# Closing a big cross-attention's output tile by tile over its last two heads, with four slots for its folded weights

## The chip, the cores and the metric

The kernel runs on one core of a Trainium2 chip. The metric is the device time of one execution in microseconds (us); the number given for a kernel is the median of several runs. TensorE (PE in the rows, its weight loads PEld) does the matrix products, VectorE is DVE, ScalarE is ACT, GpSimd is POOL, and SP is the engine that issues most of the DMAs.

## What is computed

The reference is a tower of twelve residual blocks over a hidden state `x` of 8 batches by 64 tokens by 512 columns. Four layers each have a cross-attention (x0 to x3), a self-attention (a0 to a3) and a feed-forward block (f0 to f3):

```python
x = x + _L0_xattn_ref(_layernorm(x), ctx_512, Wq, w_kc_q, w_kc_kv, W_qr, W_kr, Wo)
x = x + _L0_attn_ref(_layernorm(x), ...)
x = x + _L0_ffn_ref(_layernorm(x), ...)
...                                        # layers 1, 2, 3 alike
```

The cross-attentions of layers 0, 1 and 3 are "big": 16 heads, 1024 context rows of width 128. Their last steps are what the change touches:

```python
ctx_c = einsum('bhsl,bld->bhsd', attn, kv_rope)       # mixed context, width 128 for each head
ctx_lat = einsum('bhsd,hkd->bshk', ctx_c, w_kc_kv)    # per head: up to K = 128
out = ctx_lat.reshape(b, s, H * K) @ Wo.T             # 16 heads to 512 columns
```

## The kernel before, in words

**Layout.** The 512 token rows stand as four token tiles of 128 (`TT` = 4). All of `x` stays in SBUF. Each engine has its own hand-written program, and semaphores tie the programs together; an engine's instructions run in the order in which the code issues them. Products are made at high precision by splitting each operand in a high and a low part and adding three products: high times high, low times high, high times low.

**The output phase of a big cross-attention** (`latent_xattn` on TensorE, from L971) works head by head. For head h:

- `out_weights(h)` on TensorE (L973) multiplies the two raw weights of the head, `w_kc_kv` and `Wo`, which lie in `wo_head[h % 4]` (columns of `wq_pair`), into one folded 128x512 weight in PSUM bank `h % 4`. It waits until the raw weights have landed and, from head 4 on, until the bank is free (`w2_lo`).
- ScalarE copies the bank to the high part `w2_hi` (`copy`, L1570; `out_weights` from L1715), and VectorE writes the rest to the low part `w2_lo` (L2381) and counts the semaphore `w2_lo`. There are two slots of each, chosen by `h % 2`. ScalarE's copy of head h therefore waits for `xout_done`, that is, until the products of head h - 2 are over.
- `out(h)` on TensorE (L981) waits for `w2_lo`, then makes 12 products of 128x512: for each of the three parts, the four token tiles in turn. Token tile t is summed in the PSUM bank `acc[t]` (banks 4 to 7) over all heads. The mixed context of the heads is in `qc_hi` (in the tile `kv_r`) and `qc_lo` (in `kvT_r`).

TensorE's order is: w(2), out(0), w(3), out(1), ... w(15), out(13), out(14), out(15), where w(h) stands for `out_weights(h)`; w(0) and w(1) come earlier, among the last steps of the mixing. Only the last four products, the third part of head 15, close the four sums; the first three of them count `acc_ready`, the fourth counts `xout_done`.

**What waits for it.** VectorE's `residual` (from L2212) waits for each closed tile t, adds `acc[t]` to `x` (L2223) and takes the statistics of the tile before it (L2192); the last add is followed by the statistics of tiles 2 and 3. Then `norm` aggregates (L2201), computes the reciprocal roots in some ten small steps, and writes the normalised tiles `xn` (L2206). TensorE transposes these (L757) for the next block, here always a self-attention, and ScalarE and VectorE split the transposes into parts (L1570, L2245) before the first product of the block (L772).

**Beside it.** In x1 and x3 ScalarE also passes over 9 and 8 chunks of feed-forward weights (L1766, tiles `wstat`, two slots) to get sums of their absolute values or squares. Chunk n stands in ScalarE's queue right behind the copy of `w2_hi` of head n + 3, and waits for a DMA of about 1 MB that GpSimd issues (L2860) once the chunk before the last is done. In x3 TensorE adds these sums up across partitions in one small product (L1014) between out(14) and out(15), in bank 2.

SP reloads `wo_head[h % 4]` for head h (320 KB, L638) when w(h - 4) is done. The self-attention's first weights are fetched and split ahead, in ScalarE's iterations 9 to 13 (`roped_high`, `query_weights`, `key_weights`, `output_weights`).

Of the kernel before, what the change touches and what calls it, by code (L numbers as in the profile page):

```python
# [17 lines left out]
F32 = mybir.dt.float32  # L18
# [3 lines left out]
ALU = mybir.AluOpType  # L22
# [7 lines left out]
TT = T // P  # L30
KT = D // P
H = 16
# [163 lines left out]
def program(nc, io):  # L196
    with ExitStack() as ctx:
# [5 lines left out]
        def sem(name):  # L203
            if name not in sems:
                sems[name] = ctx.enter_context(nc.semaphore(name))
            return sems[name]
# [4 lines left out]
        acc = bank[4:8]  # L211
# [56 lines left out]
        def carve_r(cols):  # L268
            at[0] += cols
            assert at[0] <= ARENA, at[0]  # L270
            return arena_r[:, at[0] - cols:at[0]]
# [32 lines left out]


        at[0] = slot_at[0]
        w2_hi, w2_lo = [[carve_r(512) for _ in range(2)] for _ in range(2)]

        at[0] = slot_at[1]
        raw = [carve(1024) for _ in range(3)]  # L310
# [435 lines left out]
        def _(pe):  # L746
# [176 lines left out]
            def latent_xattn(st):  # L923
# [45 lines left out]
                def out_weights(h):  # L969
                    pe.wait_ge(sem(f"wo_head_in{h % 4}"), 16 * (4 * xi + h // 4 + 1))  # L970
                    if h >= 4:  # L971
                        pe.wait_ge(sem("w2_lo"), h0 + h - 3)
                    pe.matmul(bank[h % 4][:, :], wo_head[h % 4][:, 0:P], wo_head[h % 4][:, P:640], start=True, stop=True  # L973
                              ).then_inc(sem("w2_ready"), 1)

                def out(h):
                    pe.wait_ge(sem("w2_lo"), h0 + h + 1)
                    for n, (a, w) in enumerate(((qc_hi, w2_hi), (qc_lo, w2_hi), (qc_hi, w2_lo))):
                        closing = h == H - 1 and n == 2
                        for t in range(TT):  # L980
                            m = pe.matmul(acc[t][:, :], a[:, t, h // 2, :, :, h % 2].rearrange("p b s -> p (b s)"), w[h % 2], start=h == n == 0,  # L981
                                          stop=closing)
                            if closing and t < TT - 1:
                                m.then_inc(sem("acc_ready"), 1)
                    m.then_inc(sem("xout_done"), 1)

                if xi:
                    pe.wait_ge(sem("x_added"), TT * STAGES.index(st))
# [17 lines left out]
                    if st == "x0" and m % 8 in (4, 5) and m // 8 < B - 1:  # L1006
                        turn_context(m // 8 + 1, m % 8 - 4)
                pe.wait_ge(sem("ctx_lo"), g0 + GROUPS)
                for h in range(H):
                    if h + 2 < H:  # L1010
                        out_weights(h + 2)
                    elif h == H - 1 and st == "x3":
                        pe.wait_ge(sem("wstat_done"), stats_before("f3"))
                        pe.matmul(bank[2][:, 0:8], ones, wpart[:, 0:8], start=True, stop=True  # L1014
                                  ).then_inc(sem("wtotal_ready"), 1)
                    out(h)

            def roped(st):

# [548 lines left out]
        def _(act):  # L1568
# [117 lines left out]
            def latent_xattn(st):  # L1686
# [28 lines left out]

                def out_weights(h):
                    act.wait_ge(sem("w2_ready"), h0 + h + 1)
                    if h >= 2:
                        act.wait_ge(sem("xout_done"), h0 + h - 1)
                    elif h == 0:  # L1720
                        act.wait_ge(sem("mixed"), g0 + 28)
                        if xi == 0:
                            act.wait_ge(sem("kvx_out0"), 16 * (B // 2))
                    copy(w2_hi[h % 2], bank[h % 4][:, :], "w2_hi")

                rotated(st) if st == "x1" else folded(st)
                for m in range(1, STEPS + 4):
# [428 lines left out]
        def _(dve):  # L2156
# [199 lines left out]
            def latent_xattn(st):  # L2356
# [21 lines left out]

                def out_weights(h):
                    dve.wait_ge(sem("w2_hi"), h0 + h + 1)  # L2380
                    dve.tensor_tensor(w2_lo[h % 2], bank[h % 4][:, :], w2_hi[h % 2].bitcast(F32), ALU.subtract  # L2381
                                      ).then_inc(sem("w2_lo"), 1)

                rotated(st) if st == "x1" else folded(st)
# [872 lines left out]
```

## Time and profile before

| | |
|---|---|
| median of 3 runs | 2588.14 us (2586.73 to 2590.43) |
| the profiled execution | 2584.59 us, span 2582.8 us |
| busy over the span | PE 2341.6 us (91%), DVE 1597.1 us (62%), ACT 1136.7 us (44%), POOL 1072.3 us (42%) |
| output phase of x0 | 342.4 to 399.5 us of the span |
| output phase of x1 | 1157.6 to 1214.8 us |
| output phase of x3 | 2222.6 to 2282.0 us |

Times in the rows are microseconds from the start of the span. In a timeline row the first number is the start, the second the time from the start of the first to the end of the last of the instructions merged in it, then engine, line, operation, output and inputs, and how many there are; in square brackets stands how long the engine was idle before it and what it waited for. The granted clock of TensorE (PEclk) is a share of full speed: 1.00 is 2.4 GHz, 0.50 is 1.2 GHz. One product of 128x512 after another starts every 0.23 us at full clock.

### The profile page before, as it was taken

How to read it: one execution, taken by the hardware profiler on the slowest of the kernel's cores; microseconds unless marked ns; L12 is line 12 of the kernel's file. 1: busy time of each engine (PE TensorE's matmuls, PEld its weight loads, DVE VectorE, ACT ScalarE, POOL GpSimd, SP SyncE). 2: the span in 40 equal slices, each digit the busy share in tenths (PEclk: the TensorE clock that was granted, in tenths of full speed). 3: DMA queues.
4: the chain of work that ended last, by engine and by line, in shares of the span. 5: the costliest groups of instructions: out<-in, count | busy, mean ns of one | idle time of the engine just before them, and what ended most of it. 6: DMA issues, size and time to landing. Idle time of an engine off the chain costs nothing. (4 is left out here: it accounts for less than half of the span.)

```text
span 2582.8 us, 35285 instructions
## 1 busy us (share of the span) xinstructions
PE 2341.6 (91%) x13163; PEld 1952.7 (76%) x13173; DVE 1597.1 (62%) x2601; ACT 1136.7 (44%) x2046; POOL 1072.3 (42%) x846
## 2 busy tenths in 40 slices
PE   7999998998989999998899687799579999988986
PEld 6899976886876779986788466688258999767872
DVE  5677736564226777763787666444744777347776
ACT  3566632443333356654344353344124666523432
POOL 2455513442436755541454229474001555224430
PEclk9999999999999999999899798899779999989997
DMA  7422221211324222115233342121042221513320
GB/s 262 164 91 82 96 63 46 66 57 51 94 74 161 79 75 82 66 42 193 73 118 99 113 126 85 59 86 62 1 162 103 80 69 50 181 59 95 100 69 17
DMA packets 85853, 235.62 MB, mean 91 GB/s; under 512 B 8788, under 2 KB 26196, under 8 KB 77377
## 3 DMA queue, kind: packets, MB, share of 16 engines
q1 hardware_dynamic: 75472, 186.82, 21.8%
q0 software_dynamic: 10224, 46.69, 5.3%
q8 instruction: 101, 1.65, 0.3%
q14 instruction: 56, 0.45, 0.1%
HBM read 211.43 MB, written 22.05 MB: 90 GB/s over the span
## 5 line engine op out<-in xcount | busy, mean ns | idle before, releaser
L2850 POOL TENSOR_TENSOR arena<-arena 128x1024 f32<-128x1024 f32 x192 | 363.8, 1895 | 513.5 <-DVE arena L2261 513.5
L772 PE MATMUL bank<-arena_r 128*128 128x256 f32 (+1 forms) x2731 | 443.7, 307 | 4.4 <-POOL arena_r L2914 2.5
L772 PEld LDWEIGHTS bank<-arena_r 128*128 128x128 f32 x2731 | 365.8, 189 | 24.4 <-issue 4.9
L1570 ACT ACTIVATE arena_r<-bank 128x512 fp32r<-128x512 f32 x446 | 262.7, 594 | 221.9 <-PE bank L939 169.5
L2364 DVE TENSOR_TENSOR arena_r<-bank,arena_r 128x512 fp32r<-128x512 f32 x384 | 263.4, 686 | 38.4 <-ACT arena_r L1570 37.8
L1570 ACT ACTIVATE arena<-banks 128x512 f32<-128x512 f32 (+1 forms) x261 | 148.3, 569 | 256.0 <-PE banks L772 78.6
L772 PE MATMUL banks<-arena_r,kv_r 128*128 128x512 f32 x768 | 256.1, 414 | 1.3 <-DVE arena L2317 1.3
L772 PE MATMUL banks<-arena_r 128*128 128x512 f32 (+1 forms) x917 | 237.3, 397 | 13.7 <-DVE xnT_r L2245 5.7
L1588 ACT ACTIVATE arena<-banks,arena 128x1024 f32<-128x1024 f32 x192 | 214.4, 1117 | 77.2 <-DVE arena L2257 75.9
L2257 DVE TENSOR_REDUCE arena<-banks 128x1 f32<-128x1024 f32 x192 | 234.5, 1221 | 2.6 <-PE banks L772 1.0
L939 PE MATMUL bank<-const,arena 128*128 128x128 f32 x1536 | 229.6, 272 | 5.1 <-DVE kvT_r L2252 2.4
L772 PEld LDWEIGHTS banks<-arena_r 128*128 128x128 f32 x917 | 172.0, 193 | 52.5 <-DVE xnT_r L2245 7.1
L939 PEld LDWEIGHTS bank<-const,arena 128*128 128x128 f32 x1536 | 182.5, 140 | 33.5 <-issue 5.6
L2418 DVE TENSOR_TENSOR arena<-banks,const 32x512 f32<-32x512 f32 (+2 forms) x212 | 145.7, 687 | 78.4 <-PE banks L772 73.8
L772 PE MATMUL banks<-arena_r,kvT_r 128*128 128x512 f32 x504 | 184.9, 396 | 0.6 <-POOL kvT_r L2914 0.6
L1570 ACT ACTIVATE arena_r<-banks 128x512 fp32r<-128x512 f32 x146 | 86.0, 597 | 208.0 <-PE banks L757 83.9
L1139 PE MATMUL bank<-arena_r 128*128 128x512 f32 x576 | 147.6, 405 | 7.8 <-DVE arena_r L2464 5.7
L772 PEld LDWEIGHTS banks<-arena_r,kv_r 128*128 128x128 f32 x768 | 130.5, 189 | 19.0 <-DVE arena L2317 2.2
L2534 DVE TENSOR_REDUCE soft<-banks 128x4 f32<-128x512 f32 x80 | 55.1, 688 | 128.3 <-PE banks L1335 86.3
L1139 PEld LDWEIGHTS bank<-arena_r 128*128 128x128 f32 x576 | 106.4, 192 | 30.3 <-DVE arena_r L2464 7.4
L2914 POOL TENSOR_TENSOR arena_r<-wo,arena_r 128x512 fp32r<-128x512 f32 x48 | 69.4, 1445 | 138.4 <-ACT arena_r L1570 138.4
L981 PE MATMUL bank<-arena_r,kv_r 128*128 128x512 f32 x384 | 120.0, 437 | 1.6 <-DVE arena_r L2381 1.6
(311 smaller groups left out, 4436.0 us busy)
## 6 DMA issues: line engine op xcount, KB each, us to landing
arena_r<-kvx SPq DMA_DIRECT2D x32, 1024.0 KB, 5.0
kvx<-arena_r SPq DMA_DIRECT2D x8, 2048.0 KB, 6.4
wo<-in_o_a SPq DMA_DIRECT2D x64, 256.0 KB, 2.6
wq_pair<-in_o_x SPq DMA_DIRECT2D x48, 320.0 KB, 4.1
wq<-in_q_a SPq DMA_DIRECT2D x48, 256.0 KB, 2.7
wq_pair<-in_q_x SPq DMA_DIRECT2D x16, 704.0 KB, 4.0
wq_pair<-in_q_x SPq DMA_DIRECT2D x8, 1216.0 KB, 5.5
arena<-in_q_x SPq DMA_DIRECT2D x8, 1216.0 KB, 5.6
```

What stands on the lines that cost most here:

```text
L772: m = pe.matmul(out, w, a, start=start and n == 0, stop=stop and n == len(parts) - 1)
L939: m = pe.transpose(out[:, j * P:(j + 1) * P], probs[n % 4][:, (4 * half + j) * P:(4 * half + j + 1) * P], ident)
L981: m = pe.matmul(acc[t][:, :], a[:, t, h // 2, :, :, h % 2].rearrange("p b s -> p (b s)"), w[h % 2], start=h == n == 0, stop=closing)
L1139: m = pe.matmul(acc[t], parts[n][0][:, t * P:(t + 1) * P], parts[n][1], start=h == n == 0, stop=last and n == 2)
L1570: act.activation(out, in_, ACT.Copy).then_inc(sem(name), 1)
L1588: act.activation(probs[n % 4], two_banks(n % 2), ACT.Exp, bias=xneg[n % 4], accum_out=xsum[n % 4]).then_inc(sem("exp_done_x"), 1)
L2257: dve.tensor_reduce(xneg[n % 4], two_banks(n % 2), AX.XY, ALU.max, negate=True).then_inc(sem("xmax_done"), 1)
L2364: dve.tensor_tensor(pT_lo[g % 2][to], bank[4 + u % 2][:, :].rearrange("p (j c) -> p j c", j=4), pT_hi[g % 2][to].bitcast(F32), ALU.subtrac ...
L2418: return dve.tensor_tensor(out[to, :].rearrange("p (b s) -> p b s", b=B), product[rows, :].rearrange("p (b s) -> p b s", b=B), spread(tabl ...
L2534: then(dve.tensor_reduce(most, masked, AX.X, ALU.max))
L2850: pool.tensor_tensor(probs[n % 4], probs[n % 4], xinv[n % 4].broadcast_to([P, LK]), ALU.mult).then_inc(sem("normed_x"), 1)
L2914: pool.tensor_tensor(lo, slot, hi.bitcast(F32), ALU.subtract).then_inc(sem(name + "_lo"), 1)
```

## The change

- The folded weights get four slots instead of two, chosen by `h % 4`. ScalarE's copy of head h waits for the products of head h - 4 instead of h - 2, and only from head 4 on. The slots now cover the whole first context slot (4096 columns), which the last batches no longer use.
- TensorE issues w(h) one head earlier: w(2), w(3), out(0), w(4), out(1), ... w(15), out(12), out(13).
- Heads 14 and 15 are computed together, token tile by token tile (`last_outs`): for tile 0 the three products of head 14 and the three of head 15, then for tile 1, and so on. Each tile is closed by its sixth product. `xout_done` is counted twice in tile 3, so its sum is the same as before.
- In x3 the small product of the sums moves ahead of these, between out(13) and the last two heads, and waits for `w2_lo` of head 14 too, since bank 2 is that head's.

The number of instructions is the same on each engine, and so is their order on ScalarE, VectorE, GpSimd and SP.

```diff
-        w2_hi, w2_lo = [[carve_r(512) for _ in range(2)] for _ in range(2)]
+        w2_hi, w2_lo = [[carve_r(512) for _ in range(4)] for _ in range(2)]
...
                 def out(h):
                     pe.wait_ge(sem("w2_lo"), h0 + h + 1)
-                    for n, (a, w) in enumerate(((qc_hi, w2_hi), (qc_lo, w2_hi), (qc_hi, w2_lo))):
-                        closing = h == H - 1 and n == 2
+                    for n, (a, w) in enumerate(out_parts):
                         for t in range(TT):
-                            m = pe.matmul(acc[t][:, :], a[:, t, h // 2, :, :, h % 2].rearrange("p b s -> p (b s)"), w[h % 2], start=h == n == 0,
-                                          stop=closing)
-                            if closing and t < TT - 1:
+                            m = out_part(t, h, a, w, start=h == n == 0)
+                    m.then_inc(sem("xout_done"), 1)
+
+                def last_outs():
+
+                    pe.wait_ge(sem("w2_lo"), h0 + H)
+                    for t in range(TT):
+                        for h in (H - 2, H - 1):
+                            for n, (a, w) in enumerate(out_parts):
+                                m = out_part(t, h, a, w, stop=h == H - 1 and n == 2)
+                            if t == TT - 1:
+                                m.then_inc(sem("xout_done"), 1)
+                            elif h == H - 1:
                                 m.then_inc(sem("acc_ready"), 1)
-                    m.then_inc(sem("xout_done"), 1)
...
-                for h in range(H):
-                    if h + 2 < H:
-                        out_weights(h + 2)
-                    elif h == H - 1 and st == "x3":
-                        pe.wait_ge(sem("wstat_done"), stats_before("f3"))
-                        pe.matmul(bank[2][:, 0:8], ones, wpart[:, 0:8], start=True, stop=True
-                                  ).then_inc(sem("wtotal_ready"), 1)
+                out_weights(2)
+                for h in range(H - 2):
+                    if h + 3 < H:
+                        out_weights(h + 3)
                     out(h)
+                if st == "x3":
+                    pe.wait_ge(sem("w2_lo"), h0 + H - 1)
+                    pe.wait_ge(sem("wstat_done"), stats_before("f3"))
+                    pe.matmul(bank[2][:, 0:8], ones, wpart[:, 0:8], start=True, stop=True
+                              ).then_inc(sem("wtotal_ready"), 1)
+                last_outs()
...
                 def out_weights(h):
                     act.wait_ge(sem("w2_ready"), h0 + h + 1)
-                    if h >= 2:
-                        act.wait_ge(sem("xout_done"), h0 + h - 1)
+                    if h >= 4:
+                        act.wait_ge(sem("xout_done"), h0 + h - 3)
...
-                    copy(w2_hi[h % 2], bank[h % 4][:, :], "w2_hi")
+                    copy(w2_hi[h % 4], bank[h % 4][:, :], "w2_hi")
```

TensorE in x0, before: the 12 products of head 15. The number behind `bank` is the token tile's bank (4 to 7).

```order
L981 MATMUL bank4<-arena_r,kv_r 128x512 [waits w2_lo]
L981 MATMUL bank5<-arena_r,kv_r 128x512
L981 MATMUL bank6<-arena_r,kv_r 128x512
L981 MATMUL bank7<-arena_r,kv_r 128x512
L981 MATMUL bank4<-arena_r,kvT_r 128x512
L981 MATMUL bank5<-arena_r,kvT_r 128x512
L981 MATMUL bank6<-arena_r,kvT_r 128x512
L981 MATMUL bank7<-arena_r,kvT_r 128x512
L981 MATMUL bank4<-arena_r,kv_r 128x512
L981 MATMUL bank5<-arena_r,kv_r 128x512
L981 MATMUL bank6<-arena_r,kv_r 128x512
L981 MATMUL bank7<-arena_r,kv_r 128x512
```

TensorE in x0, after: the last products of heads 14 and 15, the first two tiles of four.

```order
L977 MATMUL bank4<-arena_r,kv_r 128x512 [waits w2_lo]
L977 MATMUL bank4<-arena_r,kvT_r 128x512
L977 MATMUL bank4<-arena_r,kv_r 128x512 x2
L977 MATMUL bank4<-arena_r,kvT_r 128x512
L977 MATMUL bank4<-arena_r,kv_r 128x512
L977 MATMUL bank5<-arena_r,kv_r 128x512
L977 MATMUL bank5<-arena_r,kvT_r 128x512
L977 MATMUL bank5<-arena_r,kv_r 128x512 x2
L977 MATMUL bank5<-arena_r,kvT_r 128x512
L977 MATMUL bank5<-arena_r,kv_r 128x512
```

The sum of tile 0 (bank 4) was closed by the fourth product from the end, and is now closed by the nineteenth from the end.

TensorE at the start of x0's output phase, before (w(2), out(0), w(3), out(1), w(4)):

```order
L973 MATMUL banks<-wq_pair 128x512 [waits wo_head_in2,ctx_lo]
L981 MATMUL bank<-arena_r,kv_r 128x512 [waits w2_lo]
L981 MATMUL bank<-arena_r,kv_r 128x512 x3
L981 MATMUL bank<-arena_r,kvT_r 128x512 x4
L981 MATMUL bank<-arena_r,kv_r 128x512 x4
L973 MATMUL banks<-wq_pair 128x512 [waits wo_head_in3]
```

The same place after (w(2), w(3), out(0), w(4)):

```order
L973 MATMUL banks<-wq_pair 128x512 [waits wo_head_in2,ctx_lo]
L973 MATMUL banks<-wq_pair 128x512 [waits wo_head_in3]
L977 MATMUL bank<-arena_r,kv_r 128x512 [waits w2_lo]
L977 MATMUL bank<-arena_r,kv_r 128x512 x3
L977 MATMUL bank<-arena_r,kvT_r 128x512 x4
L977 MATMUL bank<-arena_r,kv_r 128x512 x4
L973 MATMUL banks<-wq_pair 128x512 [waits w2_lo,wo_head_in0]
```

Each folded weight is made one head earlier, from w(3) on.

ScalarE at the start of x3's output phase, after (copies of heads 2 and 3, chunk 0, copy of head 4, chunk 1); before, the first row read `[waits xout_done,w2_ready] x2`:

```order
L1587 ACTIVATE arena_r<-banks 128x512 [waits w2_ready] x2
L1783 ACTIVATE arena,wpart<-arena 128x2048 [waits wstat_in1]
L1587 ACTIVATE arena_r<-banks 128x512 [waits xout_done,w2_ready]
L1783 ACTIVATE arena,wpart<-arena 128x2048 [waits wstat_in0]
L1587 ACTIVATE arena_r<-banks 128x512 [waits xout_done,w2_ready]
```

The order of the copies and chunks is as it was; only what the copies wait for has changed.

## Rows read from the trace of the kernel before

**Rows 1.** Waits of TensorE over the span: us in total, times, longest.

```profile
PE banks L757 <- DVE xn L2206: 57.5, 7, 16.6
```

**Rows 2.** Timeline of the end of x0: TensorE's last products, VectorE behind them.

```profile
398.39 1.10 PE L981 MATMUL bank<-arena_r,kv_r 128*128 128x512 f32 x4
...
398.82 1.29 DVE L2223 TENSOR_TENSOR x<-bank,x 128x512 f32<-128x512 f32 x2 [3.52 <-PE bank L981]
...
401.82 0.68 DVE L2223 TENSOR_TENSOR x<-bank,x 128x512 f32<-128x512 f32 x1
402.41 1.28 DVE L2192 BATCH_NORM_STATS2 stat<-x 128x6 f32<-128x512 f32 x2
403.60 0.36 DVE L2201 BATCH_NORM_AGGREGATE mv<-stat 128x2 f32<-128x6 f32 x4
...
406.78 3.67 PE L757 MATMUL banks<-const,xn 128*128 128x128 f32 x16 [7.29 <-DVE xn L2206]
```

**Rows 3.** Timelines of the ends of x1 and x3: last products, and the aggregate.

```profile
1213.72 1.10 PE L981 MATMUL bank<-arena_r,kv_r 128*128 128x512 f32 x4
...
1218.93 0.36 DVE L2201 BATCH_NORM_AGGREGATE mv<-stat 128x2 f32<-128x6 f32 x4
...
2280.93 1.10 PE L981 MATMUL bank<-arena_r,kv_r 128*128 128x512 f32 x4
...
2286.22 0.36 DVE L2201 BATCH_NORM_AGGREGATE mv<-stat 128x2 f32<-128x6 f32 x4
```

**Rows 4.** Timeline of the end of a0, whose head 15 goes tile by tile.

```profile
627.21 3.67 PE L757 MATMUL banks<-const,xn 128*128 128x128 f32 x16 [6.01 <-DVE xn L2206]
```

**Rows 5.** Timeline of TensorE where the output phases start, and w(3), w(4) of x0.

```profile
342.38 1.13 PE L973 MATMUL banks<-wq_pair 128*128 128x512 f32 x2 [0.94 <-DVE kvT_r L2376]
...
346.14 1.02 PE L973 MATMUL banks<-wq_pair 128*128 128x512 f32 x2
...
349.80 1.02 PE L973 MATMUL banks<-wq_pair 128*128 128x512 f32 x2
...
1157.56 1.12 PE L973 MATMUL banks<-wq_pair 128*128 128x512 f32 x2 [0.94 <-DVE kvT_r L2376]
...
2222.57 1.12 PE L973 MATMUL banks<-wq_pair 128*128 128x512 f32 x2 [0.94 <-DVE kvT_r L2376]
```

**Rows 6.** Timeline inside x3's output phase: a chunk, the low part behind it, out(9), L1014.

```profile
2254.06 1.91 ACT L1766 ACTIVATE arena<-arena 128x2048 f32<-128x2048 f32 x1 [4.67 <-DMA arena<-in_w_f]
...
2256.58 0.69 DVE L2381 TENSOR_TENSOR arena_r<-banks,arena_r 128x512 fp32r<-128x512 f32 x1 [6.47 <-ACT arena_r L1570]
...
2257.33 1.21 PE L981 MATMUL bank<-arena_r,kv_r 128*128 128x512 f32 x4 [0.69 <-DVE arena_r L2381]
...
2278.84 0.28 PE L1014 MATMUL banks<-wpart,const 128*128 128x8 f32 x2
```

**Rows 7.** DMA issues in x3's output phase: count, KB each, median us to landing.

```profile
arena<-in_w_f POOLq DMA_DIRECT2D x8, 1024.0 KB, 6.5
wq_pair<-in_o_x SPq DMA_DIRECT2D x11, 320.0 KB, 5.5
```

**Rows 8.** Stretches: us, PE, PEld, DVE, ACT, POOL busy (instructions), PEclk, DMA share, GB/s.

```profile
411.00:414.00 3.00, 2.13 (x9) 1.78 (x10) 0.69 (x1) 0.09 (x1) 0.00 (x0) 0.98 0.00 0
...
2294.00:2297.00 3.00, 2.52 (x6) 2.03 (x7) 0.43 (x1) 0.00 (x0) 0.00 (x0) 0.50 0.00 0
...
1533.00:1536.00 3.00, 1.60 (x8) 1.60 (x9) 2.56 (x8) 1.38 (x3) 0.44 (x1) 0.69 0.91 272
```

**Rows 9.** Timelines: transposes after f1 and in x3, and products of a1 at both clocks.

```profile
1534.40 1.97 PE L757 MATMUL banks<-const,xn 128*128 128x128 f32 x8 [4.44 <-DVE xn L2206]
...
1908.64 2.38 PE L757 MATMUL banks<-const,xn 128*128 128x128 f32 x16
...
1229.07 1.68 PE L772 MATMUL banks<-arena_r 128*128 128x256 f32 x8
...
1232.48 1.12 PE L772 MATMUL banks<-arena_r 128*128 128x256 f32 x8
```

**Rows 10.** The chain of work that ended last, at the start of a3: start us, us.

```profile
2294.48 7.75 PE banks L772 x24
2302.23 2.77 PE bank L772 x12
```

More of the change, by code:

```diff
@@ L974, in out_weights, with out_part @@
                               ).then_inc(sem("w2_ready"), 1)
+                def out_part(t, h, a, w, start=False, stop=False):
+                    return pe.matmul(acc[t][:, :], a[:, t, h // 2, :, :, h % 2].rearrange("p b s -> p (b s)"), w[h % 4],
+                                     start=start, stop=stop)
+                out_parts = ((qc_hi, w2_hi), (qc_lo, w2_hi), (qc_hi, w2_lo))
                 def out(h):
                     pe.wait_ge(sem("w2_lo"), h0 + h + 1)
-                    for n, (a, w) in enumerate(((qc_hi, w2_hi), (qc_lo, w2_hi), (qc_hi, w2_lo))):
-                        closing = h == H - 1 and n == 2
+                    for n, (a, w) in enumerate(out_parts):
                         for t in range(TT):
-                            m = pe.matmul(acc[t][:, :], a[:, t, h // 2, :, :, h % 2].rearrange("p b s -> p (b s)"), w[h % 2], start=h == n == 0,
-                                          stop=closing)
-                            if closing and t < TT - 1:
+                            m = out_part(t, h, a, w, start=h == n == 0)
[9 more added lines that the diff above has]
+                            elif h == H - 1:
                                 m.then_inc(sem("acc_ready"), 1)
-                    m.then_inc(sem("xout_done"), 1)
                 if xi:
@@ L2380, in out_weights @@
                     dve.wait_ge(sem("w2_hi"), h0 + h + 1)
-                    dve.tensor_tensor(w2_lo[h % 2], bank[h % 4][:, :], w2_hi[h % 2].bitcast(F32), ALU.subtract
+                    dve.tensor_tensor(w2_lo[h % 4], bank[h % 4][:, :], w2_hi[h % 4].bitcast(F32), ALU.subtract
                                       ).then_inc(sem("w2_lo"), 1)
```

## The prediction

> **What bounds the kernel now.** The waits of TensorE come first, since it is busy 91% of the span. Its largest entry is the wait of the transposes for the normalised tiles `xn`, 57.5 us in 7 waits [rows 1]: at the end of a block nothing else is left to do, and the chain runs through VectorE. Three of the waits follow the big cross-attentions. The timeline of x0's end shows one: the last four products start at 398.39 and end at 399.49, the first add starts at 398.82, the last at 401.82, the aggregate at 403.60, and the transposes at 406.78 after 7.29 us without a product [rows 2]. VectorE is never idle in between: eight steps of about 0.60 us stand between the first closed tile and the aggregate. So TensorE's last product is not what the aggregate waits for; VectorE's queue is, since all four sums close within 0.7 us. The second view is the timeline of the output phase itself, where TensorE is busy but for a few stalls in x3 [rows 6].
>
> **The tail.** From the end of the last product to the aggregate it is 403.60 - 399.49 = 4.11 us in x0, 1218.93 - 1214.82 = 4.11 in x1 and 2286.22 - 2282.03 = 4.19 in x3 [rows 2, 3]. After the change the tiles close six products apart, 6 x 0.23 = 1.4 us (twelve products in 2.77 us are 0.23 apart [rows 10]). Behind each closed tile VectorE has one add and one statistic, 1.2 us, which is less than 1.4, so it keeps up, and when tile 3 closes only its add and the statistics of tiles 2 and 3 are left. This takes 403.60 - 401.82 = 1.78 us [rows 2]. The first add starts right behind its product: tile 0 closes 3 x 0.23 before 399.49, at 398.79, and the add starts at 398.82. So the tail becomes 1.81 us. The saving is 2.30 + 2.30 + 2.38 = **7.0 us**. A neighbour speaks for the kind of gain: a0 closes its tiles three products apart, 0.7 us, too fast for VectorE to keep up, and its gap is 6.01 us instead of 7.29 [rows 4], 1.28 less with half the spacing. Six apart should give a gap of 7.29 - 2.3 = 5.0 us.
>
> The number of products is the same, and nothing is added to TensorE's queue. Twelve products in a row into one bank are as fast as products that go round the banks: 12 take 2.77 us, or 0.23 each [rows 10]. What comes behind the aggregate moves as one: the roots, `xn`, the transposes and the splits wait for VectorE alone. The next block's first weights have been split ahead. The bounds for the tail are 0 (something else is late behind it) and 7.0.
>
> **The stalls of x3.** x0's output phase takes 399.49 - 342.38 = 57.11 us, a head 349.80 - 346.14 = 3.66 us. x1's takes 1214.82 - 1157.56 = 57.26 and x3's 2282.03 - 2222.57 = 59.46 [rows 2, 3, 5]. Of the 2.35 us by which x3 is longer than x0, about 0.3 is the small product L1014 (busy 0.28 [rows 6]), which stays; 2.05 is stall, and in x1 0.15. Its cause is in [rows 6]: ScalarE stands 4.67 us before a chunk for its DMA, the copy of the next `w2_hi` is queued behind the chunk, the low part follows at 2256.58, and TensorE gets out(9) at 2257.33. With four slots the copy for head h may run when w(h) is done, which is three heads before out(h), 3 x 3.66 = 11 us, where now it runs after out(h - 2), one head before. So ScalarE has 7.3 us more in hand. But it now arrives at each chunk earlier and finds its DMA not landed; the chunks are then paced by 6.5 us of landing [rows 7] plus some 2.1 of ScalarE (1.91 and the read of the sum) and 0.5 of issue, 9.1 us for a pair, 4.6 for each. Chunk 0, asked for at the phase's start, lands no sooner than 2222.57 + 6.5 = 2229.1, and as two are in flight I take 2230. Chunk 7 then ends near 2230 + 3 x 9.1 + 4.2 = 2261.5, and the copy behind it (head 11) is ready 1.3 us later, at 2262.8; out(11) is due at 2222.57 + 2 x 0.86 + 11 x 3.66 = 2264.5 (0.86 is a folded product: 3.66 less twelve products at 0.233). It just holds. I take 1.9 of the 2.2 us; bounds 0 and 2.2. The small product waits for the last chunk one head earlier than now, some ten us after it is done: nothing.
>
> **Raw weights.** w(h) comes one head earlier, so its DMA has less time at the start of the phase. The load for head 6 goes out after w(2), at about 2223.4, and w(6) now stands before out(3), at 2222.57 + 2 x 0.86 + 3 x 2.8 + 2 x 0.86 = 2234.4. That is 11 us for a landing of 5.5 [rows 7]. Later the distance is four heads, 14.6 us, as before. Cost zero. With this cover gone everything behind w(h) in TensorE's queue would wait, out(h - 3) first, and with it ScalarE.
>
> **The clock of TensorE.** After each of the three gaps the granted clock is at 0.50 (1.2 GHz) for a while, and how long differs: in x0 it is back by the first products (0.98 over 411 to 414), in x3 it is 0.50 over 2294 to 2297 [rows 8]. What this costs now: sixteen transposes take 3.67 us after the gap and 2.38 where TensorE had been at work [rows 2, 9], about 0.9 us each time on the path beside ScalarE and VectorE, 2.7 in all; in a1 sixteen products at the slow rate, 1.68 for eight against 1.12 [rows 9], 1.1 us; in a3 7.75 us for 24 products against 24 x 0.231 = 5.54 [rows 10], 2.2 us. Together 6.0 us, which a gap of 5.0 us could spare at most. Behind a gap of 4.44 the clock was at 0.69 over the stretch with the transposes [rows 8, 9], so low for part of it only. On the other side x0 may pay as x3 does, 2.2 us. The middle of -6.0 and +2.2 is -1.9; I take **-2.0 us**: a shorter gap should be a shorter low stretch on average.
>
> The Trainium skill, page "TensorE: Matmul & The Clock Gate", section "Why this matters for your kernels", says that idle gaps between bursts of products throw the array back to half clock, and this case's trace agrees for gaps of 7.29, 6.01 and 4.44 us. By that rule the shortened gap still costs what it costs now.
>
> **Sum.** Against the profiled execution: 2584.59 - 7.0 - 1.9 - 2.0 = 2573.7 us, a gain of 10.9. That execution is 3.55 us below the median of the runs shown, and the gain is taken off the median: 2588.14 - 10.9 = **2577.2 us**. A measurement can tell 0.2%, 5.2 us, from no change.
>
> **Rivals.**
>
> *The clock falls as now* (0.17). The tail and the stalls go, the clock term is nil: 2588.14 - 8.9 = 2579.2. The rule of the Trainium skill named above comes out here. For it: after 4.44 and 6.01 us the clock did fall [rows 4, 8, 9].
>
> *The tail is late for something else* (0.09). If the first product of the self-attention, or the transposes, waited for GpSimd's or ScalarE's splits or for a transfer, the 7.0 us would shrink; with none of it left the time is 2588.14 - 1.9 = 2586.2. Against it: TensorE's wait before L757 is put down to `xn` in all three, and the splits ahead are issued before the phase ends.
>
> *ScalarE is worse off in x3* (0.06). If the chunks' DMAs slow down because they now meet the raw weights' loads, the stalls stay or grow to twice, 2.2 us more instead of 1.9 less: 2588.14 - 7.0 + 2.2 = 2583.3.
>
> *Raw weights come too late, slower than before* (0.05). Place: w(4) to w(15) of x1 and x3, while the chunks fill the DMA engines. Price: what the landing takes over 14.6 us, for each of some 20 heads; to undo 10.9 us and lose 5.2 more it takes 0.8 us for a head, a landing of 15.4 us, against 5.5 now [rows 7]. It decides from there on: 2593.3 us. Against it: nothing adds a byte of traffic, the loads only bunch.
>
> **How the numbers follow.** The forecast has 0.63, with a range of its own of 2573 to 2581. Together with the rivals 8 in 10 lie between 2571.5 (the clock gives most of its 6.0 us) and 2583.3 (the third rival). Faster by over 0.2% is below 2583.0: the forecast, the first rival and half of the third, 0.83; within 0.2% 0.12; slower 0.05.
>
> **What would show it.** In the changed kernel's timeline of x0's end: the add of tile 0 some 4.1 us ahead of TensorE's last product's end, idle time of VectorE between the adds, the aggregate 1.8 us after that end, and the transposes after a gap of 5.0 us instead of 7.3. In x3: the phase 57.4 to 57.7 us long, no wait of TensorE for L2398 (now L2381), ScalarE's waits for the chunk DMA longer than now. The clock: low stretches after the three gaps shorter in sum than now. The prediction is wrong if the gap shrinks by less than 2 us, if the gap shrinks but the first L772 is no earlier against the phase's end, or if a wait for `wq_pair` appears before L973.

## The result, and the profile after

| | before | after |
|---|---|---|
| median, first timing (4 runs each) | 2589.07 us (2586.73 to 2590.43) | 2570.95 us (2569.76 to 2575.18) |
| the profiled execution | 2584.59 us, span 2582.8 | 2570.53 us, span 2568.7 |

The ratio is 0.9934, with an interval of 0.9917 to 0.9951: faster by more than the 0.2% that a measurement can tell. The two profiled executions are 14.1 us apart. The changed kernel was timed twice more, beside other runs of the kernel before (below). There it gained less, so the first timing alone is likely to overstate the gain.

TensorE's waits over the span, us in total, times, longest; the row answers to [rows 1]:

```profile
PE banks L757 <- DVE xn L2223: 48.1, 7, 14.0
```

It has fallen by 9.4 us. Of this 6.9 us belong to the three big cross-attentions. The rest is the wait at a1's end, 16.56 us before and 14.03 now, and it is no gain of the change. The rows there, before:

```profile
1427.40 3.29 PE L1139 MATMUL bank<-arena_r 128*128 128x512 f32 x12 [0.69 <-ACT arena_r L1570]
1428.36 10.72 DVE L2492 TENSOR_SCALAR arena<-arena 128x26 f32<-128x26 f32 x1
1432.12 6.93 POOL L2988 MEMSET kvT<- 128x8192 f32 x1
...
1447.25 3.67 PE L757 MATMUL banks<-const,xn 128*128 128x128 f32 x16 [16.56 <-DVE xn L2206]
```

and after:

```profile
1422.74 5.32 PE L1156 MATMUL bank<-arena_r 128*128 128x512 f32 x12 [0.69 <-ACT arena_r L1587]
1423.71 10.22 DVE L2509 TENSOR_SCALAR arena<-arena 128x26 f32<-128x26 f32 x1
1426.97 6.92 POOL L3005 MEMSET kvT<- 128x8192 f32 x1
...
1442.09 3.27 PE L757 MATMUL banks<-const,xn 128*128 128x128 f32 x16 [14.03 <-DVE xn L2223]
```

Behind the end of GpSimd's clearing of `kvT` the transposes come 8.20 us later in both. What differs is TensorE's last twelve products of a1: 3.29 us at a granted clock of 1.00 before, 5.32 us at 0.53 after. The wait is shorter because the products ahead of it took longer. The profiles of e3_warm_after and e6_pad, two forms of the changed kernel, have the 16.6 again, and that of e4_warm_before, the kernel before with products added, has 14.0.

The end of x0 in the timeline shows what happened; it answers to [rows 2]:

```profile
395.47 0.69 DVE L2240 TENSOR_TENSOR x<-bank,x 128x512 f32<-128x512 f32 x1 [5.68 <-PE bank L977]
...
396.87 0.69 DVE L2240 TENSOR_TENSOR x<-bank,x 128x512 f32<-128x512 f32 x1 [0.71 <-PE bank L977]
...
397.48 0.69 DVE L2209 BATCH_NORM_STATS2 stat<-x 128x6 f32<-128x512 f32 x1
...
398.27 0.69 DVE L2240 TENSOR_TENSOR x<-bank,x 128x512 f32<-128x512 f32 x1
...
399.24 0.40 PE L977 MATMUL bank<-arena_r,kv_r 128*128 128x512 f32 x1
399.67 0.69 DVE L2240 TENSOR_TENSOR x<-bank,x 128x512 f32<-128x512 f32 x1
400.28 1.27 DVE L2209 BATCH_NORM_STATS2 stat<-x 128x6 f32<-128x512 f32 x2
401.47 0.36 DVE L2218 BATCH_NORM_AGGREGATE mv<-stat 128x2 f32<-128x6 f32 x4
...
404.64 3.67 PE L757 MATMUL banks<-const,xn 128*128 128x128 f32 x16 [5.01 <-DVE xn L2223]
```

The four adds of VectorE stand 1.40 us apart, each right behind the product that closes its tile. The first is 4.17 us ahead of the end of TensorE's last product (399.24 + 0.40 = 399.64), where before it was 0.67 ahead. VectorE waits for TensorE (the 0.71 us in brackets), no longer TensorE's sums for VectorE. Behind the last product only one add and two statistics are left, and the aggregate starts 1.83 us after that end instead of 4.11. In x1 and x3 it is the same:

```profile
1219.20 1.11 PE L757 MATMUL banks<-const,xn 128*128 128x128 f32 x4 [5.02 <-DVE xn L2223]
```

```profile
2275.61 0.40 PE L977 MATMUL bank<-arena_r,kv_r 128*128 128x512 f32 x1
...
2281.02 3.63 PE L757 MATMUL banks<-const,xn 128*128 128x128 f32 x16 [5.02 <-DVE xn L2223]
```

The start of x3's output phase on TensorE, which answers to [rows 5], with the small product and ScalarE's first chunk:

```profile
2218.73 1.99 PE L973 MATMUL banks<-wq_pair 128*128 128x512 f32 x4 [0.93 <-DVE kvT_r L2393]
...
2223.98 1.91 ACT L1783 ACTIVATE arena<-arena 128x2048 f32<-128x2048 f32 x1 [2.63 <-DMA arena<-in_w_f]
...
2270.00 0.28 PE L1031 MATMUL banks<-wpart,const 128*128 128x8 f32 x2
```

The phase is 2276.01 - 2218.73 = 57.28 us long, where it was 59.46 [rows 3, 5]. No wait of TensorE for the low part of the folded weights is left in it. ScalarE waits longer for the same chunks. The waits of ScalarE over the span, before:

```profile
ACT arena L1766 <- DMA arena<-in_w_f: 10.7, 5, 4.7
```

and after:

```profile
ACT arena L1783 <- DMA arena<-in_w_f: 15.5, 8, 2.8
```

The delay of the DMA is still there, and even larger in sum. It stands on ScalarE, which has three heads of lead, and no longer reaches TensorE.

### The profile page after: what moved, and what is told of

Same layout as the page of the kernel before. It is cut to its first block and busy times, and to the rows that moved or that the text cites. A ratio compares the mean times of both kernels' runs of the same rounds, so it can differ in the third digit from the quotient of the medians.

```text
span 2568.7 us, 35280 instructions
## 1 busy us (share of the span) xinstructions
PE 2337.5 (91%) x13163; PEld 1948.7 (76%) x13173; DVE 1591.5 (62%) x2601; ACT 1135.3 (44%) x2046; POOL 1073.5 (42%) x846
## 5 line engine op out<-in xcount | busy, mean ns | idle before, releaser
L939 PE MATMUL bank<-const,arena 128*128 128x128 f32 x1536 | 229.6, 272 | 5.1 <-DVE kvT_r L2269 2.4
```

Source lines behind the costliest of these rows:

```text
L939: m = pe.transpose(out[:, j * P:(j + 1) * P], probs[n % 4][:, (4 * half + j) * P:(4 * half + j + 1) * P], ident)
```

## The experiments

The kernels of one group were timed in turn with the kernel before on one chip, each group on a chip of its own. The first group is e1_slots to e4_warm_before, the second e5_again to e8_warm_all, the third e9_best to e11_once_more. The medians of the kernel before in them were 2586.05 (24 runs), 2584.43 (15) and 2584.86 us (15).

| kernel | median, us | runs | ratio to before, interval | gap before L757 in x0, x1, x3 |
|---|---|---|---|---|
| e1_slots | 2581.70 | 12 | 0.9988 [0.9978, 0.9998] | 7.29, 7.29, 7.37 |
| e2_onehead | 2579.87 | 12 | 0.9979 [0.9966, 0.9992] | 5.99, 5.99, 5.99 |
| e3_warm_after | 2569.57 | 6 | 0.9940 [0.9926, 0.9955] | filled |
| e4_warm_before | 2577.34 | 6 | 0.9971 [0.9958, 0.9983] | filled |
| e5_again | 2574.95 | 5 | 0.9964 [0.9951, 0.9978] | 5.01, 5.02, 5.02 |
| e6_pad | 2580.80 | 11 | 0.9986 [0.9977, 0.9996] | 7.40, 7.40, 7.38 |
| e7_warm_tail | 2569.29 | 5 | 0.9938 [0.9924, 0.9951] | filled |
| e8_warm_all | 2564.78 | 5 | 0.9923 [0.9909, 0.9936] | filled |
| e9_best | 2563.75 | 6 | 0.9919 [0.9904, 0.9934] | filled |
| e10_before_all | 2575.77 | 9 | 0.9959 [0.9943, 0.9975] | filled |
| e11_once_more | 2572.39 | 7 | 0.9957 [0.9940, 0.9973] | 5.02, 5.02, 5.01 |

### The two halves of the change

e1_slots keeps the four slots and the early folded weights, and closes the sums as before:

```diff
-                            m = out_part(t, h, a, w, start=h == n == 0)
+                            m = out_part(t, h, a, w, start=h == n == 0, stop=h == H - 1 and n == 2)
+                            if h == H - 1 and n == 2 and t < TT - 1:
+                                m.then_inc(sem("acc_ready"), 1)
...
-                last_outs()
+                out(H - 2)
+                out(H - 1)
```

> The changed kernel with its four slots and its earlier folded weights, but heads 14 and 15 closed as before (part by part over the four tiles). Theory (the tail is worth 7 us and the clock the rest): the gaps before the transposes are 7.3 us again in all three places, x3's output phase stays at 57.3 us, and the kernel is 2.2 us faster than before (ratio 0.999). Rival (the four slots or the earlier weights carry the gain that the tail does not explain): 8 to 11 us faster than before (ratio 0.996 to 0.997).

Measured: 0.9988 of the kernel before, 3.1 us, where the theory had 2.2 and the rival 8 to 11. The gaps are the old ones to a hundredth, while x3's phase is as short as in the changed kernel: from 2223.88 to 2281.23, 57.35 us.

```profile
2223.88 1.98 PE L973 MATMUL banks<-wq_pair 128*128 128x512 f32 x4 [0.93 <-DVE kvT_r L2396]
...
2280.13 1.10 PE L977 MATMUL bank<-arena_r,kv_r 128*128 128x512 f32 x4
2288.59 3.67 PE L757 MATMUL banks<-const,xn 128*128 128x128 f32 x16 [7.37 <-DVE xn L2226]
```

So the shorter gaps come from the order of the last products, and the shorter phase of x3 from the four slots together with the earlier folded weights. No run has one of these two without the other, so their shares stay open.

e2_onehead does half of the second part, head 15 only:

```diff
+                out(H - 2)
                 last_outs()
...
-                        for h in (H - 2, H - 1):
+                        for h in (H - 1,):
```

> The changed kernel, but only head 15 goes tile by tile, head 14 part by part as before. VectorE needs 1.2 us for a tile and gets one every 0.7 us. Theory: the gap before the transposes is 6.0 us in all three places, 1.28 us less than before each, so 3.8 + 2.2 = 6.0 us faster than before and whatever the clock gives for a gap of 6.0 us (0 to 4). Rival (the clock's share hangs on the gap being short enough, like a step): 6 us faster and no more.

Measured: 0.9979, 5.4 us, with gaps of 5.99 us. The interval reaches from 2 to 9 us, so it doesn't tell whether the clock gave something on top of the 6.0 us of the theory. VectorE's rows in x0 show why three products for a tile are not enough:

```profile
397.50 1.39 DVE L2241 TENSOR_TENSOR x<-bank,x 128x512 f32<-128x512 f32 x2 [7.78 <-PE bank L977]
398.81 0.68 DVE L2210 BATCH_NORM_STATS2 stat<-x 128x6 f32<-128x512 f32 x1
399.41 0.67 DVE L2241 TENSOR_TENSOR x<-bank,x 128x512 f32<-128x512 f32 x1
400.00 0.68 DVE L2210 BATCH_NORM_STATS2 stat<-x 128x6 f32<-128x512 f32 x1
400.60 0.67 DVE L2241 TENSOR_TENSOR x<-bank,x 128x512 f32<-128x512 f32 x1
401.19 1.27 DVE L2210 BATCH_NORM_STATS2 stat<-x 128x6 f32<-128x512 f32 x2
```

From the first add on VectorE has no idle time: a tile closes every 0.7 us and takes it 1.2. It falls behind by 1 us, as a0's end did before [rows 4]. Six products, 1.4 us, are the first spacing here that it keeps up with.

e6_pad leaves the change as it is and puts work on VectorE into the gap, which takes the tail's gain back and leaves the order of the products:

```diff
+                if st in XL:
+                    for i in range(4):
+                        dve.bn_stats(padding[:, i, :], x[:, TT - 1, :])
```

> The changed kernel with four statistics of tile 3 added on VectorE behind the last ones in each of the three places (4 x 0.60 = 2.4 us, into a tile that nobody reads), so that the gap of TensorE is 7.4 us again and the order of the products stays as changed. Theory (the gap is what counts, by itself and through the clock): all but the stalls of x3 is lost, 2 to 3 us faster than before, as with the closings undone. Rival (the order of the products itself, or the earlier close, gives something beyond the gap): 7 us slower than the changed kernel and no more, 9 to 10 us faster than before.

Measured: 0.9986, 3.6 us; the gaps are 7.38 to 7.40 us.

```profile
401.36 2.46 DVE L2252 BATCH_NORM_STATS2 padding<-x 128x6 f32<-128x512 f32 x4
403.73 0.37 DVE L2219 BATCH_NORM_AGGREGATE mv<-stat 128x2 f32<-128x6 f32 x4
```

With 2.4 us more of VectorE in each tail, most of the gain is gone; the 3.6 us left are near the 2.2 of the stalls. Against e5_again in the same group it is 0.0022, 5.7 us, for 7.2 us of longer gaps, within what the intervals allow. So what the change takes off the chain behind the last product is worth about its length in the time.

### The changed kernel again

e5_again and e11_once_more are the changed kernel itself, in the second and the third group.

> The changed kernel itself, timed again beside the others. Theory (the first timing holds): 15 to 18 us faster than before. Rival (of the 18 us of the first timing a good part was the scatter of the few executions): 9 to 12 us faster.

> The changed kernel itself once more, beside the two filled kernels. If the first timing's 18 us was scatter of the clock and the second one's 9.3 us is the change, this gives 8 to 11 us under the kernel before (ratio 0.9957 to 0.997). If the second timing was the outlier and a clock term is real, it gives 12 us or more (ratio 0.9953 or less).

Measured: 0.9964 and 0.9957, that is 9.3 and 11.1 us, where the first timing had 17. The gaps are the same to 0.01 us in all three profiles, so the difference between the timings is not in the gaps. e5_again falls in its rival's range, that a good part of the first timing was scatter. e11_once_more lies on the border of its two cases, and only more runs together tell more. The 16 runs of the changed kernel in the three timings have a mean of 2573.0 us, the 54 runs of the kernel before in the three groups 2585.2: 12.2 us, give or take 2.1 (95%). This leans on the first timing. By the means the three timings gave 17.1, 9.2 and 12.2 us. The second and the third alone, each beside the kernel before on one chip, have 12 runs with a mean of 2573.5 us against 30 with 2584.4: 10.9 us, give or take 2.6.

The scatter between executions of one kernel goes largely with TensorE's clock. Take as low time the share by which the mean granted clock is below 1.00, twice, times the run's length. Over the 54 runs of the kernel before, the time goes up by 0.22 us for each microsecond of low time, with a correlation of 0.76; over the 16 of the changed one by 0.23, with 0.91. The changed kernel has 216.5 us of low time on average, the kernel before 229.6. The difference, 13 us give or take 8, is worth 13 x 0.22 = 2.9 us. With it taken out the change is worth 9.3 us. But the timings differ in this: the changed kernel has 211 us of low time in the first and 212 in the third, and 228 in the second, where the kernel before has 229. So a saving of low time isn't settled.

### What the shorter gap does to the clock

Whether the clock stays low into the products behind a gap can be read in each profile. The table counts those of the three gaps in which the granted clock is still 0.50 or 0.51 in the second stretch of 4 us behind the start of the transposes:

| gap | kernels | still low |
|---|---|---|
| 7.3 to 7.4 us | before, e1_slots, e6_pad | 6 of 9 |
| 5.99 us | e2_onehead | 3 of 3 |
| 5.0 us | after, e5_again, e11_once_more | 2 of 9 |

The rows of x1 in the kernel before (us, busy times of the engines, PEclk, DMA share, GB/s):

```profile
1222.11:1226.11 4.00, 3.67 (x16) 3.27 (x16) 3.21 (x6) 2.08 (x4) 0.00 (x0) 0.50 0.00 0
1226.11:1230.11 4.00, 2.91 (x13) 2.92 (x14) 0.87 (x2) 0.30 (x1) 0.00 (x0) 0.50 0.00 0
```

and in e11_once_more:

```profile
1215.06:1219.06 4.00, 3.44 (x16) 3.03 (x16) 3.39 (x6) 2.32 (x4) 0.00 (x0) 0.57 0.00 0
1219.06:1223.06 4.00, 3.15 (x26) 3.15 (x27) 0.69 (x1) 0.07 (x1) 0.00 (x0) 1.00 0.00 0
```

The transposes are at the low clock in both. The second stretch is at the full one only in the latter, and twice as many products start in it. In the first profile of the changed kernel x0 is one of the two exceptions:

```profile
404.64:408.64 4.00, 3.67 (x16) 3.27 (x16) 3.21 (x6) 2.08 (x4) 0.00 (x0) 0.50 0.00 0
408.64:412.64 4.00, 2.91 (x7) 2.33 (x8) 0.87 (x2) 0.31 (x1) 0.00 (x0) 0.50 0.00 0
```

So there is no certain gain, but the odds seem to have moved: 9 of 12 longer gaps against 2 of 9, a split so wide that chance alone would give it about 3 times in 100 if the cases were independent. The low time around the gaps, from 12 us ahead of the first transpose to 18 us behind it and summed over the three places, says the same. It is 30.6 to 34.1 us in the profiles with the longer gaps (before, e1_slots, e2_onehead, e6_pad) and 21.0, 20.5 and 10.4 us in those with 5.0 us (after, e5_again, e11_once_more). These are single profiles of each kernel.

### The gaps filled

To take the clock out of the comparison, TensorE issues products of zeros in the gaps. They wait for nothing and nobody reads their result.

```diff
+                if st in ("a0", "a1", "a3"):
+                    pe.wait_ge(sem("zeroed"), 5)
+                    for _ in range(20):
+                        pe.matmul(bank[3][:, :], zerob[:, 0:P], zerob[:, :], start=True, stop=True)
                 for t in range(TT):
                     pe.wait_ge(sem("xn_done"), TT * n + t + 1)
```

e3_warm_after is the changed kernel with this, e4_warm_before the kernel before with 30 products in place of 20, for its longer gap.

> The changed kernel with 20 added products of zeros (bf16, 128x512, about 0.22 us each, 4.4 us) in each of the three gaps behind a big cross-attention, so that TensorE is at work while VectorE normalises. Nothing waits for them but the transposes, which start at 5.0 us anyway. Theory (the clock falls in the gap and costs time behind it): the granted clock is 1.00 through the transposes and first products, and the kernel is 3 to 5 us faster than the changed one. Rival (the clock costs little, the transposes are paced by ScalarE and VectorE): within 1 us of the changed one.

> The kernel before with 30 added products of zeros (about 6.6 us) in each of its three gaps of 7.3 us. Theory (a good part of what the change gained beyond 9 us is clock): this kernel is 7 to 9 us faster than before, and 9 us slower than the changed kernel with its gaps filled, which has the same clock and differs by the tail and the stalls alone. Rival (the clock's share is the same for both gaps): both gain the same from the filling, and the distance between the two filled kernels is as large as between before and after, 16 us or more.

Measured: 0.9940 and 0.9971. Between the two filled kernels lie 0.0031, 8.0 us, near the 9 of the theory and half of the rival's 16. e4_warm_before is 7.5 us faster than the kernel before. e3_warm_after was not timed beside the changed kernel; against its ratios in the other groups, 0.9964 and 0.9957, it is some 4 to 6 us faster, so the clock does cost time. The transposes run at full clock in both. Behind them the clock falls in three of the six places: in e3_warm_after behind x0 and x3, in e4_warm_before behind x0. The rows of e3_warm_after behind x0:

```profile
402.64 2.02 PE L761 MATMUL banks<-const,xn 128*128 128x128 f32 x16 [0.68 <-DVE xn L2227]
406.50 1.99 PE L776 MATMUL banks<-arena_r 128*128 128x512 f32 x4 [1.84 <-DVE xnT_r L2266]
```

```profile
402.00:405.00 3.00, 2.02 (x16) 1.68 (x16) 2.95 (x7) 1.67 (x4) 0.00 (x0) 1.00 0.00 0
405.00:408.00 3.00, 1.50 (x4) 1.23 (x5) 1.44 (x3) 0.40 (x1) 0.00 (x0) 0.77 0.00 0
408.00:411.00 3.00, 3.00 (x11) 2.37 (x10) 0.00 (x0) 0.00 (x0) 0.00 (x0) 0.66 0.00 0
```

The sixteen transposes take 2.02 us instead of 3.67, and the first product of a0 comes 3.86 us behind the first transpose. The same product in the kernel before and in the changed one:

```profile
411.87 1.19 PE L772 MATMUL banks<-arena_r 128*128 128x512 f32 x4 [1.41 <-DVE xnT_r L2245]
```

```profile
409.73 2.07 PE L772 MATMUL banks<-arena_r 128*128 128x512 f32 x4 [1.41 <-DVE xnT_r L2262]
```

It comes 5.09 us behind the first transpose in both (411.87 - 406.78 and 409.73 - 404.64), so the low clock in the transposes costs 1.23 us in a gap. In e3_warm_after TensorE then stands 1.84 us for the splits, and it is in the first products of a0 that the clock is down. e7_warm_tail adds six products of zeros there, behind the last transpose, in bank 4.

> The changed kernel with 20 products of zeros in each of its three gaps, as in e3, and 6 more (1.3 us) in the hole between the transposes and the first product of the self-attention (1.84 us in e3). In e3 the clock stayed up through the transposes and then fell by the first products (0.66 over 408 to 411). Theory (it fell for what TensorE did in and around the transposes): the clock stays at 1.00 through the first products, and the kernel is 3 to 5 us faster than the changed one. Rival: the clock falls all the same, and the kernel is as fast as e3.

```profile
404.76 2.02 PE L762 MATMUL banks<-const,xn 128*128 128x128 f32 x16 [0.69 <-DVE xn L2231]
406.62 1.46 PE L766 MATMUL bank<-zerob 128*128 128x512 bf16 x6
408.62 1.19 PE L780 MATMUL banks<-arena_r 128*128 128x512 f32 x4 [0.54 <-DVE xnT_r L2270]
```

```profile
407.00:410.00 3.00, 2.46 (x12) 1.45 (x10) 1.57 (x3) 0.52 (x2) 0.00 (x0) 1.00 0.00 0
410.00:413.00 3.00, 3.00 (x15) 2.45 (x14) 0.11 (x1) 1.28 (x3) 0.00 (x0) 1.00 0.00 0
```

The first product comes 3.86 us behind the first transpose, as in e3_warm_after, so the six cost nothing, and the clock stays at 1.00 behind all three gaps. The time is 0.9938, not to be told from 0.9940: the clock did as the theory had it, and the time as the rival. What the clock lost in e3_warm_after's first products is below what a timing shows.

e8_warm_all fills all seven gaps in which TensorE waits for `xn`: 20 products in a0, a1 and a3, 24 in f0, 58 in f1, 16 in x2 and 34 in a2. e9_best has the six behind the transposes as well, and e10_before_all is the kernel before with all of it (30 in the three long gaps).

> The changed kernel with products of zeros in all seven gaps behind a block whose transposes wait for VectorE: 20 in each of the three behind the big cross-attentions, 24 before f0, 58 before f1, 16 before x2, 34 before a2, each a little shorter than its gap. Theory (the clock costs at each gap as it does at these): 6 to 12 us faster than the changed kernel, mean granted clock above 0.97. Rival (the clock falls behind the transposes anyway): within 3 us of e3.

> The changed kernel with products of zeros issued by TensorE in all seven gaps in which it would wait for VectorE's normalised tiles (20 each before a0, a1 and a3; 24, 58, 16 and 34 before f0, f1, x2 and a2), and six more between the transposes and the first product of a0, a1 and a3. Nothing is left out. If the granted clock is what the gaps cost, the time is 10 to 13 us under the changed kernel's in this job, a ratio to the kernel before near 0.992, mean granted clock 0.968 or more, and all gap terms gone. If the six more products only delay the first product, it is no faster than without them: ratio 0.9925 to 0.994.

> The kernel before with the same products of zeros in the same seven gaps (30 instead of 20 in the three that are 7.3 us long, so that they fill the longer gap). Nothing is left out. It sets the change's own effect apart from the clock: if the change is worth tail and stalls alone (6.9 + 2.2 us and 0.2), this kernel is 9.2 us slower than the one with 20 products and the changed order (8 to 10.5), so its ratio to the kernel before is near 0.9955. If the shorter gaps had brought a clock term of 2 us or more of their own, the difference between the two filled kernels is smaller than that between the two unfilled ones by this much.

Measured: 0.9923, 0.9919 and 0.9959. e8_warm_all is 10.6 us under the changed kernel in its group, within the 6 to 12 of the theory; its mean granted clock is 0.968, a little short of the 0.97 named. Filling is worth 10.6 us for the kernel before (0.9959), and 9.8 us for the changed one (0.9919 against 0.9957), just under the 10 to 13 expected. e9_best is the fastest kernel of this study, 21 us under the kernel before. That its six more products bring anything over e8_warm_all isn't shown. Between e9_best and e10_before_all, with the clock held in the gaps of both, lie 10.5 us in the means, give or take 3.9; 9.2 were expected if the change were worth tail and stalls alone. This is 1.7 less than the 12.2 between the means of the unfilled ones in this group, as a clock term of the change would have it, but the margin is too wide to show that. TensorE's wait for `xn`,

```profile
PE banks L762 <- DVE xn L2214: 8.7, 6, 4.0
```

is that of e10_before_all over the span, and that of e9_best is

```profile
PE banks L762 <- DVE xn L2231: 5.8, 6, 1.5
```

2.5 of the 2.9 us between them are a1's end again, 4.0 us against 1.5 behind its 58 products, which the clock of a1's last products sets and not the change. A filled gap is not shorter. The products of zeros stand in it in place of the wait, so what they give is the clock.

## Why the prediction was right, and where it was off

**The tail** was right in mechanism and size. The gaps shrank by 2.28, 2.27 and 2.35 us, 6.9 in sum for 7.0 forecast; the add of tile 0 4.17 us ahead of the last end (4.1 forecast), the aggregate 1.83 behind it (1.81) and the gap of 5.0 us all came as worked out. e1_slots and e2_onehead show that the spacing of the closed tiles does it, and e6_pad that the length of VectorE's chain behind the last product counts in the time.

**Products in a row into one bank** cost nothing: six go into each tile's bank in turn, and tile 0 to tile 3 close 1.40 us apart, six times 0.233.

**The stalls of x3** gave 2.18 us for 1.9 forecast; the phase of 57.3 us is a tenth below the 57.4 that was named. The estimate of chunk 0 was too careful. It starts 5.25 us after the phase's start, not 7.5, since its DMA landed earlier. The eighth starts at 2254.31, so they are 4.33 us apart where 4.6 was taken. ScalarE's copy behind it ends at 2256.80, and out(11) was due at about 2218.73 + 2 x 0.86 + 11 x 3.66 = 2260.7: it was not a close call. The other two phases became 0.07 and 0.14 us shorter.

**Raw weights** were no cost, as forecast: no wait for `wq_pair` stands before L973.

**The clock**, -2.0 us, was the middle between two bounds and the weakest term, so a hit on it is in part luck. Over all runs it comes to about -2.9 us, with a margin from its low time alone that reaches from 1 to 5 us, and behind the 5.0 us gaps the low clock lasts into the products in 2 cases of 9. The direction agrees with the forecast; the size isn't shown. The bound of 6.0 us had 2.7 us for the transposes, 0.9 for each gap. That share was priced too low, at 1.23 us measured, and the change could give nearly none of it: the transposes are still mostly at the low clock behind all nine of the shorter gaps, and in x0 the first product comes 5.09 us behind the first of them as before. The rival in which the clock falls as now, with 8.9 us of gain, is less likely by all runs (12.2, give or take 2.1), but it isn't ruled out: it lies within the margin of the two later timings (10.9, give or take 2.6).

The Trainium skill, page "TensorE: Matmul & The Clock Gate", section "Why this matters for your kernels", has idle gaps put the array back to half clock. The rows agree for every gap of 5.0 to 7.4 us, 21 of 21: the stretch of 4 us behind it, with the transposes, is at 0.50 to 0.58. The difference between the gaps is in how far into the next products the low clock reaches.

**The sum** was -10.9 us. The two later timings give 10.9, give or take 2.6, all runs 12.2, give or take 2.1, and 9.3 us are found in the profile as shorter gaps and phases (6.90 + 2.18 + 0.07 + 0.14). That one of these meets the forecast to the tenth is luck, with margins of this size. The time itself, 2570.95, lies 6.2 us under the forecast and 0.5 us under the range of 2571.5 to 2583.3. What was off is neither the tail nor the stalls but the last step, the gain taken off the median of three runs. That median, 2588.14, is 2.9 us above the mean of the kernel before in 54 later runs (2585.2). The four runs of the changed kernel in the first timing were 2.1 us under the mean of its 16 (2573.0). Both are scatter. The low end was called the case in which the clock gives most of its 6.0 us. Off the median of 2588.14 all three terms at their bounds give 2588.14 - 7.0 - 2.2 - 6.0 = 2572.9, so 2571.5 lies under all of them, and left 1.4 us for the scatter of two medians of so few runs. Single runs of the kernel before spread from 2577.69 to 2594.89 us.

## What to carry to other kernels

Where several sums close together at the end of a phase and one engine works through them, reorder the last products tile by tile, over as many heads as it takes to make the products for a tile last longer than what the consumer does with it; then only one tile's work stays behind the last product. When a producer's copy stands in a queue behind something that waits for a DMA, more slots let the DMA's delay end before it is felt. Before the size of a gain of half a per cent is believed, look at the mean granted clock of the runs compared, and time it again beside the kernel before. And before a wait that fell is counted as a gain, look whether the work ahead of it only took longer.

## What the runs showed of the hardware

- The granted clock of identical programs differs from execution to execution, 0.952 to 0.963 in the runs of the third group that left the gaps open, and much of their spread goes with it: 0.22 us for each microsecond at the low clock, with a correlation of 0.76 over 54 runs of the kernel before.
- Transposes at full clock behind a filled gap did not always keep the clock: it fell behind them in 3 of 6 places (e3_warm_after, e4_warm_before). In e3_warm_after, with 20 products of zeros ahead of the transposes, it was at 0.77 and 0.66 in the next two stretches of x0. With six more products behind the transposes it stayed at 1.00 in all three places of e7_warm_tail.
- Sixteen transposes at the low clock put the first product 5.09 us behind the first of them, at full clock 3.86 us.
- Products of zeros in seven gaps, which compute nothing, made either kernel about 10 us faster, nearly as much as the change itself.
- At a1's end an instruction of VectorE on 128x26 elements takes 9.9 to 10.7 us in all 13 profiles, and ends 0.03 to 0.04 us behind GpSimd's clearing of `kvT` (6.92 to 6.94 us). The next one, also of 128x26, takes 0.32. TensorE's longest wait for `xn` stands behind it. That the clearing holds VectorE up is the reading that fits; no run moves it to show this.
